# The stretch between threshold search and expert products: signs by ScalarE and TensorE, folds over experts, tile tables on VectorE, earlier gathers

### What is the reference?

```python
def ffn(x, gate_w, experts):                 # x: [8, 4096, 512], already with attention added
    y = layernorm(x)
    gates = sinkhorn(y @ gate_w)             # 8 rounds, [8, 4096, 8 experts]
    gate_values, routed_idx = top_k(gates.T, 4096 // 8)
    hard = (gate_values > 0.5)
    gate_values = hard + gate_values - gate_values
    routed = take_along_axis(y, routed_idx)
    out_e = (routed @ experts) * gate_values
    out = zeros_like(y); out[routed_idx] = out_e
    return x + out
```

### Which lines change?

ScalarE computes the sign of threshold minus gate on the transposed gates in four quarters, TensorE transposes these 16-bit signs back, and ScalarE copies them from PSUM; VectorE compares the signs with zero, where it compared the gates with the threshold. Two reductions over the 8 experts become three pairwise operations each. `et_i` comes from one comparison and one product on TensorE in place of GpSimd's chain of fourteen operations, and VectorE makes `oh_t`. GpSimd's memset and its first scatters move to the start of the search. GpSimd gathers as soon as the first indices are copied, ahead of its wait for the whole table. All of the experts' remainder products are spread over the Sinkhorn rounds, from the first one on. (Lines of context are left out in part.)

```diff
...
@@ -197,8 +196,9 @@
         dest = sb("dest", [P, B], F32)
-        et_f = sb("et_f", [P, 2, TABLE], F32)
-        et_c = sb("et_c", [P, TABLE], F32)
+        et_c = sb("et_c", [P, TABLE], F16)
+        first_w = sb("first_w", [P, 1], F16)
+        start_p = sb("start_p", [P, 1], F32)
         et_i = sb("et_i", [P, TABLE], I32)
@@ -209,6 +209,8 @@
         win_b = y_w[:, 0:(B - 1) * P // 2].bitcast(F16).rearrange("p (b l) -> p b l", l=P)
+        sign_w = work_b[:, 0:KX // 2].bitcast(F16)
+        sign = work_b[:, KX // 2:KX].bitcast(F16)
         oh_t = work_c[:, 0:B * TABLE // 2].bitcast(F16).rearrange("p (b n) -> p b n", b=B)
...
@@ -446,23 +451,11 @@
             pool.wait_ge(s_el, X * CH)
+            pool.wait_ge(s_gc, 4)
             nc.gpsimd.memset(big[:, half:half + (AHEAD + 4) * E], 0.0).then_inc(s_zero, 1)
             nc.gpsimd.memset(idx_s[:, :], int(EMPTY)).then_inc(s_zero, 1)
             pool.wait_ge(s_zero, 2)
-            pool.wait_ge(s_place, 1)
-            nc.gpsimd.memset(et_f[:, 0], 0.0).then_inc(s_et, 1)
-            for j in range(1, X):
-                nc.gpsimd.tensor_scalar(et_c[:, :], iota_t[:, :], start[:, j:j + 1], None, ALU.is_ge).then_inc(s_et, 1)
-                pool.wait_ge(s_et, 2 * j)
-                nc.gpsimd.tensor_tensor(et_f[:, j % 2], et_f[:, (j + 1) % 2], et_c[:, :], ALU.add).then_inc(s_et, 1)
-                pool.wait_ge(s_et, 2 * j + 1)
-            nc.gpsimd.tensor_copy(et_i[:, :], et_f[:, (X - 1) % 2]).then_inc(s_table, 1)
-            for b in range(B):
-                ins = nc.gpsimd.tensor_scalar(oh_t[:, b], iota_t[:, :], dest[:, b:b + 1], None, ALU.is_equal)
-            ins.then_inc(s_dest, 1)
@@ -477,8 +470,6 @@
                 pool.wait_ge(s_st[i], NPAIR // 2 * 16)
-            pool.wait_ge(s_table, 3)
-            nq = pool.value_load(nq_i[0:1, 0:1], min_val=1, max_val=TILES // 4)
@@ -488,6 +479,8 @@
                 gather(j)
+            pool.wait_ge(s_table, 3)
+            nq = pool.value_load(nq_i[0:1, 0:1], min_val=1, max_val=TILES // 4)
             with pool.Fori(0, TILES // (AHEAD * RB)) as block_of_rounds:
@@ -609,7 +602,7 @@
             expert_high(1)
-            for j in range(X - 1):
+            for j in range(X):
                 expert_rest(j)
@@ -636,7 +629,25 @@
-            expert_rest(X - 1)
+            w = HT * P // 4
+            def copy_signs(q):
+                act.wait_ge(s_sgT, q + 1)
+                nc.scalar.activation(sign.rearrange("p (r h q c) -> p q h r c", h=2, q=4, c=HT // 4)[:, q],
+                                     bank[1 + q][:, 0:w].rearrange("p (h r c) -> p h r c", h=2, c=HT // 4),
+                                     ACT.Copy).then_inc(s_sgc, 1)
+            act.wait_ge(s_cand, BITS + 2)
+            for q in range(4):
+                nc.scalar.activation(sign_w[:, q * w:(q + 1) * w], gT[:, q * w:(q + 1) * w], ACT.Sign,
+                                     bias=cand[0:2 * BX].bitcast(F32), scale=-1.0).then_inc(s_sg, 1)
+                if q > 0:
+                    copy_signs(q - 1)
+            copy_signs(3)
+            act.wait_ge(s_etp, 1)
+            nc.scalar.activation(et_i[0:1, :], bank[7][0:1, 0:TABLE], ACT.Copy).then_inc(s_table, 1)
@@ -883,6 +894,8 @@
             chain(V.tensor_reduce(win_s[:, :], win_f[:, :], AX.X, ALU.add))
+            chain(V.tensor_single_scalar(first_w[:, :], win_s[:, :], 0.0, ALU.is_equal))
+            chain(V.tensor_tensor(first_w[:, :], first_w[:, :], mask_a[:, 0:1], ALU.is_gt))
             chain(V.scalar_tensor_tensor(tok_v[:, :], tok_i[:, :], 0.0, tok_i[:, :], ALU.is_ge, ALU.add))
@@ -915,10 +928,9 @@
             V.tensor_scalar(junk, gT, c_f, -CAP / 2, ALU.is_gt, ALU.add, accum_out=cnt[0:T2]).then_inc(s_cnt, 1)
-            V.tensor_scalar(spread[0:BX, 0], ones1[0:BX, :], c_f[0:BX], None, ALU.mult)
             dve.wait_ge(s_tot, BITS + 2)
             chain(V.tensor_scalar(need1[0:BX], total1[0:BX], -1.0 / SLOPE, None, ALU.mult))
-            V.tensor_scalar(spread[0:BX, 1], ones1[0:BX, :], need1[0:BX], None, ALU.mult).then_inc(s_cnt, 1)
+            V.tensor_scalar(spread[0:BX, :], ones1[0:BX, :], need1[0:BX], None, ALU.mult).then_inc(s_cnt, 1)
...
@@ -948,18 +957,20 @@
-            (above, equal), (prefix, low), (flag, chosen) = f16(Bw), f16(Cw), f16(A)
+            above, equal = lg16[:, 0:KX], lg16[:, KX:2 * KX]
+            (prefix, low), (flag, chosen) = f16(Cw), f16(A)
             for j in range(X):
                 V.tensor_scalar(rows3(flag)[:, :, j], by_row(G)[:, :, j], 0.5, 2.0 * (j + 1), ALU.is_gt, ALU.add)
             dve.wait_ge(s_tot, BITS + 3)
-            chain(V.tensor_copy(thr_need[:, :, :], bank[5][:, 0:2 * BX].rearrange("p (a r) -> p a r", a=2)))
-            chain(V.tensor_tensor(rows3(equal), by_row(G), of_row3(thr_need[:, 0]), ALU.is_equal))
+            V.tensor_copy(need[:, :], bank[5][:, 0:BX])
+            dve.wait_ge(s_sgc, 4)
+            chain(V.tensor_single_scalar(equal, sign, 0.0, ALU.is_equal))
             chain(V.tensor_tensor_scan(prefix, one1[:, :].to_broadcast([P, KX]), equal, 0.0, ALU.mult, ALU.add))
             starts(prefix)
-            V.tensor_tensor(rows3(above), by_row(G), of_row3(thr_need[:, 0]), ALU.is_gt)
-            chain(V.scalar_tensor_tensor(lim[:, :], prev[:, :], 1.0, thr_need[:, 1], ALU.add, ALU.add))
+            V.tensor_single_scalar(above, sign, 0.0, ALU.is_lt)
+            chain(V.scalar_tensor_tensor(lim[:, :], prev[:, :], 1.0, need[:, :], ALU.add, ALU.add))
             dve.wait_ge(s_sum, ROUNDS + 1)
@@ -968,8 +979,16 @@
             chain(V.tensor_tensor(chosen, chosen, flag, ALU.mult))
-            chain(V.tensor_reduce(m_max[:, :].rearrange("p (b t) -> p b t", b=B),
-                                  chosen.rearrange("p (b j t) -> p b t j", b=B, j=X), AX.X, ALU.max))
+            def over_experts(a, tmp, out, op):
+                n = X * TB // 2
+                a, tmp = a.rearrange("p (b c) -> p b c", b=B), tmp[:, 0:B * n].rearrange("p (b c) -> p b c", b=B)
+                chain(V.tensor_tensor(tmp, a[:, :, 0:n], a[:, :, n:2 * n], op))
+                chain(V.tensor_tensor(a[:, :, 0:n // 2], tmp[:, :, 0:n // 2], tmp[:, :, n // 2:n], op))
+                chain(V.tensor_tensor(out.rearrange("p (b t) -> p b t", b=B), a[:, :, 0:TB], a[:, :, TB:2 * TB], op))
+            over_experts(chosen, low, m_max[:, :], ALU.max)
             active, prefix = f16(Bw)
@@ -1012,12 +1031,14 @@
             chain(V.tensor_reduce(dest[:, :], sel[:, :].rearrange("p (j b) -> p b j", j=X), AX.X, ALU.add))
-            V.tensor_scalar(dest[:, :], dest[:, :], win_s[:, :], None, ALU.add).then_inc(s_place, 1)
+            V.tensor_scalar(dest[:, :], dest[:, :], win_s[:, :], None, ALU.add)
+            chain(V.tensor_tensor(win_f[:, :], start[:, :], mask_a[:, :], ALU.mult))
+            chain(V.tensor_reduce(start_p[:, :], win_f[:, :], AX.X, ALU.add))
+            V.tensor_scalar(et_c[:, :], iota_t[:, :], start_p[:, :], None, ALU.is_ge).then_inc(s_cmp, 1)
             places = A
             chain(V.tensor_tensor(rows2(places), rows2(prefix), of_row(lim[:, :]), ALU.add))
             chain(V.tensor_tensor(places, places, active, ALU.mult))
-            chain(V.tensor_reduce(row.rearrange("p (b t) -> p b t", b=B),
-                                  places.rearrange("p (b j t) -> p b t j", b=B, j=X), AX.X, ALU.add))
+            over_experts(places, Cw, row, ALU.add)
@@ -1044,6 +1065,10 @@
                                     ALU.mult).then_inc(s_oh, 1)
+                if b == 1:
+                    for b_t in range(B):
+                        ins = V.tensor_scalar(oh_t[:, b_t], iota_t[:, :], dest[:, b_t:b_t + 1], None, ALU.is_equal)
+                    ins.then_inc(s_dest, 1)
                 if b > 1:
@@ -1264,8 +1289,7 @@
                 nc.tensor.matmul(bank[0][:, 0:BX], ones1[:, :], part[:, :], start=True, stop=True).then_inc(s_sum, 1)
-                if r > 0:
-                    expert_rest(r - 1)
+                expert_rest(r)
@@ -1296,19 +1320,32 @@
             nc.tensor.matmul(bank[5][0:T2, 0:1], pair[0:T2, 0:T2], cnt[0:T2], start=False, stop=True).then_inc(s_tot, 1)
+            def signs_to_tokens(q):
+                pe.wait_ge(s_sg, q + 1)
+                o = bank[1 + q][:, 0:HT // 4 * P].rearrange("p (n c) -> p c n", c=HT // 4)
+                for c in range(HT // 4):
+                    t = q * (HT // 4) + c
+                    ins = nc.tensor.matmul(o[:, c], sign_w[0:T2, t * P:(t + 1) * P], ident16[0:T2, 0:T2], start=True, stop=True)
+                ins.then_inc(s_sgT, 1)
+            signs_to_tokens(0)
+            signs_to_tokens(1)
             pe.wait_ge(s_cand, BITS + 2)
             pe.wait_ge(s_cnt, BITS + 2)
             nc.tensor.matmul(bank[5][0:T2, 0:1], pair[0:T2, 0:T2], cnt[0:T2], start=True, stop=True).then_inc(s_tot, 1)
+            signs_to_tokens(2)
+            signs_to_tokens(3)
             pe.wait_ge(s_cnt, BITS + 3)
-            for a in range(2):
```

(18 more changed lines are left out.)

### What did one profiled run look like?

One profiled execution on the slowest core, in us unless ns is written; L12 is line 12 of the kernel. 1 busy time (PEld: TensorE's weight loads), 2 busy tenths in 40 slices (PEclk: granted clock), 3 DMA queues, 4 the chain that ended last, 5 costly groups with the idle time before them and its releaser, 6 DMA issues.

```text
span 1206.0 us, 25862 instructions
## 1 busy us (share of the span) xinstructions
PE 968.0 (80%) x7748; PEld 709.1 (59%) x7749; DVE 1034.2 (86%) x2135; ACT 722.9 (60%) x1823; POOL 626.1 (52%) x1097
## 2 busy tenths in 40 slices
PE   7999999999999999998426542121659999999995
PEld 6988888888888888886112221111535555555552
DVE  5999999999999999998899977898757777777774
ACT  3567777777777777777713345402635555555552
POOL 7876656566666656662000000015936666666664
PEclk9999999999999999999867865565679999999998
DMA  5547777676777767674822100000024555545541
GB/s 176 150 136 246 245 237 249 230 249 226 248 242 243 248 229 247 228 252 183 334 84 70 35 0 0 0 1 0 1 70 160 168 166 166 163 164 171 169 148 48
DMA packets 59320, 192.41 MB, mean 160 GB/s; under 512 B 10462, under 2 KB 10462, under 8 KB 59232
## 3 DMA queue, kind: packets, MB, share of 16 engines
q1 hardware_dynamic: 42912, 143.30, 35.7%
q0 software_dynamic: 16320, 47.98, 12.1%
HBM read 103.43 MB, written 93.32 MB: 163 GB/s over the span
## 4 chain that ended last, share of the span: by engine, by line
DVE 49%; PE 24%; issue 12%; POOL 9%; ACT 3%; POOLq 1%; DMA 1%; SPq 0%; DVEq 0%; ACTq 0%
DVE y_pair L747 10%; DVE stats L737 10%; DVE big L758 9%; DVE qkv L751 4%; POOL big L484 3%; PE bank L1350 2%; PE q_banks L1372 2%; PE q_banks L1373 2%; PE q_banks L1374 2%; PE bank L1372 2%; PE bank L1374 2%; PE bank L1373 2%; PE bank L1157 2%; DVE mvx L742 2%; POOL qT L464 2%
## 5 line engine op out<-in xcount | busy, mean ns | idle before, releaser
L1171 PE MATMUL q_banks<-w_hi,y_pair 128*128 128x200 f16 x1024 | 258.7, 253 | 4.6 <-DVE g_lo L771 4.0
L1172 PE MATMUL q_banks<-w_lo,y_pair 128*128 128x200 f16 x1024 | 258.0, 252 | 0.0
L1173 PE MATMUL q_banks<-w_hi,y_pair 128*128 128x200 f16 x1024 | 258.0, 252 | 0.0
L545 ACT ACTIVATE squares<-big,mvx 128x512 f16<-128x512 f32 x256 | 186.2, 729 | 65.8 <-DVE big L758 65.8
L395 POOL TENSOR_SCALAR y<-big,nm,rs 128x512 f32<-128x512 f32 x256 | 194.7, 768 | 14.0
L538 ACT ACTIVATE y_pair<-bank 128x512 f16<-128x512 f32 x256 | 152.8, 597 | 65.5 <-PE bank L1157 65.5
L747 DVE TENSOR_TENSOR y_pair<-bank,y_pair 128x512 f16<-128x512 f32 x256 | 174.7, 682 | 10.5 <-ACT y_pair L538 10.2
L737 DVE BATCH_NORM_STATS2 stats<-big 128x6 f32<-128x512 f32 x256 | 174.8, 684 | 0.0
L1157 PE MATMUL bank<-ident,y 128*128 128x128 f32 x1024 | 155.2, 275 | 1.6 <-POOL y L395 1.3
L1157 PEld LDWEIGHTS bank<-ident,y 128*128 128x128 f32 x1024 | 126.2, 141 | 47.0 <-POOL y L395 3.2
L473 POOL DMA_INDIRECT out_dram<-big,idx_s x100 | 102.5, 1025 | 70.8 <-issue 70.8
(11 more groups left out here) (262 smaller groups left out, 2496.5 us busy)
## 6 DMA issues: line engine op xcount, KB each, us to landing
big<-in_L_attn_x_dram SPq DMA_DIRECT2D x128, 512.0 KB, 4.4
out_dram<-big SPq DMA_DIRECT2D x128, 512.0 KB, 2.9
big<-in_L_ffn_experts_dram SPq DMA_DIRECT2D x8, 1024.0 KB, 5.5
big<-out_dram,idx_g POOLq DMA_INDIRECT x104, 3.4
out_dram<-big,idx_s POOLq DMA_INDIRECT x100, 2.8
big<-in_L_attn_wo_dram SPq DMA_DIRECT2D x2, 128.0 KB, 2.9
big<-in_L_attn_wq_dram SPq DMA_DIRECT2D x1, 128.0 KB, 2.7
big<-in_L_attn_wk_dram SPq DMA_DIRECT2D x1, 128.0 KB, 3.0
```

The costliest lines, as they stand in the source:

```text
L545: nc.scalar.activation(squares[:, k % 4], xr[:, m % RING, i], ACT.Square, bias=mvx[:, k, 0:1], scale=-1.0, accum_out=ssq1[:, k:k + 1]).the ...
L1171: nc.tensor.matmul(o, y_hi[:, k % 4, f], w_hi[:, c, w], start=c == 0, stop=False)
L1172: nc.tensor.matmul(o, y_hi[:, k % 4, f], w_lo[:, c, w], start=False, stop=False)
L1173: ins = nc.tensor.matmul(o, y_lo[:, k % 4, f], w_hi[:, c, w], start=False, stop=c == CH - 1)
```

### How long did it take before?

| | |
|---|---|
| median of 3 runs | 1206.34 us |
| profiled execution: its time, its span | 1207.77 us, 1206.0 us |
| busy share PE, DVE, ACT, POOL | 80%, 86%, 60%, 52% |
| 777 to 836 us: DVE, ACT, PE, POOL busy | 52.81, 2.39, 9.92, 14.57 us; granted clock 0.56 |
| 836 to 887 us: DVE, ACT, PE, POOL busy | 38.35, 31.48, 29.37, 37.78 us; granted clock 0.70 |
| 900 to 1206 us: DVE, ACT, PE, POOL busy | 221.26, 170.94, 290.97, 196.44 us; granted clock 0.98 |
| L961, compare gates with threshold (128x2048 f32 to f16) | 3.83 us |
| L975, eight compares of 128x256 f16 | 1.18 us together |
| L946, the CAST of 128x63, the second time | 0.21 us |
| L627, ScalarE, copy of 128x512 from PSUM, one of four | 0.57 us |
| first two experts' high parts (L603), start and length | 599.48, 602.18 us; 1.91 us each |
| L1266, first and second round's sum, start | 607.04, 620.07 us |
| L1045, product of 128x640 f16: first three, last ones | 1.10, 1.09, 1.09; 0.48 us |

### Faster or slower?

Change in run time: -1.7%.

The changed kernel takes 1185.62 us (median of 4 runs, 1185.36 to 1186.91) against 1206.83 for the kernel before (4 runs, 1205.66 to 1208.68): ratio 0.9825, 95% interval 0.981 to 0.9841, or 21.2 us by the medians. The two profiled spans differ by 22.4 us (1206.0 and 1183.6).

A forecast was written before the change was run, and what follows sets the result against it. VectorE was taken to carry the path almost alone, busy 52.8 of 59 us from 777 to 836. Gains of 10.5 + 8 + 3.3 = 22 us, up to 1.5 more, gave 1183.5 us, range 1178 to 1190; faster 0.97.

The forecast's parts named there:

- between search and places: VectorE's serial chain from the search's end to the places of windows: 10.5 us gone in sum.
- the window batches: After the places: one-hots moved to VectorE and no GpSimd beside it, 8 us net, limited by TensorE's half clock.
- the gathers: First gather needs only its indices, not the table's rest and a register load: 3.3 us earlier.
- small operations: Small operations such as L1023 and the spread: up to 1.5 us more gain, beyond the 22 us sum.
- the earlier products of the experts' remainders: Products moved one round earlier find their first expert ready at 601.4 us, before the first sum at 607.
- The comparisons: Two threshold comparisons behind the search, 3.85 and 3.83 us, become 0.6 to 1.2 each on 16-bit signs: about 6 gone.
- The CAST that stood beside GpSimd's memset: Between search and places: CAST of 2.31 us took 0.21 elsewhere, so 2.1 gone if the early memset delays nothing.
- the strongest way to the other side: GpSimd's memset and scatter issues slow VectorE through the 65 us search, signs arrive late: gains eaten, about 1210 us.
- Folds for the strided reductions: Between search and places: two reductions of 3.57 and 3.63 us become folds of some 1.5 and 2.3: 3.4 gone.
- The stall of 7.7 us: Window batches: GpSimd's one-hots end at 869.8 and hold VectorE for 7.7 us; on VectorE they cost about 1.3.
- the slow operations beside GpSimd: First window batches: without GpSimd beside VectorE, slow operations go (L1045 at 1.1 us against 0.48), worth some 2 us.
- The expert loop moves as a whole: The expert loop behind the gathers is unchanged, so it starts and ends earlier by the whole gain.

### Why was the prediction right, and where its steps were off?

The forecast was 1183.5 us, 22 to 23.5 us faster, with a range of 1178 to 1190; measured were 1185.62 us and 21.2 us by the medians, a gain of 1.75%, under 2% but clear of the runs' scatter. The forecast's terms add up a little otherwise than it wrote: 10.7 us between search and places (written 10.5), 8.4 for the window batches (written 8) and 3.3 for the gathers make 22.4. The traces also give 22.4 us, in part by luck: 11.5 us up to the first window operation, 9.0 in the window batches, 2.65 for the gathers and 0.1 to the first expert product, less 0.8 us lost in the expert loop. The gathers were put 0.65 us too high and the loss was not in the sum; small operations, of which the forecast allowed up to 1.5 us more, made up for both.

**The main cause.** Two things make most of the gain. One is GpSimd's chain for the tile tables, 14 operations for the experts of the tiles and then 8 comparisons (one-hots) that tell to which tile a window of places belongs. It ran beside VectorE, slowed it, was held up by it and ended after it was needed: with that whole chain put back alone, the kernel took 1193.39 us, 7.8 over the changed kernel, and in its trace (the slowest execution, 1196.93 us) VectorE stood 8.68 us in one wait. The other is VectorE's own serial chain behind the search, where two float32 comparisons of 3.8 us became 0.7 us each: with the comparisons put back alone it took 1190.67 us, 5.0 over by the medians and 6.6 by the trace from the end of the search. The early gathers add 2.5 us (1188.14 us without them). The rest is read from the traces alone: 3.0 us for the folds and 2.1 for the CAST. No run put the folds back, nor the earlier products of the experts' remainders; the search's first count starts at 712.1 us before and 712.0 after, so the latter cost nothing, as forecast.

**The comparisons: about 6 us gone, right.** Comparing 16-bit signs in place of float32 gates saved 3.85 + 3.83 - 0.68 - 0.69 = 6.3 us in VectorE's chain. The signs were ready at 786.0, as VectorE finished its flags.

**The CAST that stood beside GpSimd's memset: 2.1 us, right.** It fell from 2.31 to 0.21 us. With the memset moved over the scan, the CAST took 0.58 us in the profiled execution and ended with the memset; that kernel took 1188.83 us by the median, and where its other executions, at 1188.0 to 1189.7 us, lose time is not shown. At the start of the search, where the change put it, the memset costs nothing that shows: the search's loop, from its first count to the first full count, took 65.45 us before, 65.60 after, and 65.68 with the memset moved out of it again. So the strongest way to the other side, a search slowed by GpSimd and late signs, did not come about.

**Folds for the strided reductions: 3.4 us forecast, 3.0 measured.** The second fold, in float32, gave 1.07 us, not 1.3. The operations took what was forecast (together 1.41 us in 16 bits and 2.34 in float32, forecast 1.5 and 2.3); left out was the pause of about 0.1 us behind each operation, three in place of one.

**Window batches: 8 us forecast, 9.0 measured, with one step wrong.** From the first window operation to the copy of the first indices VectorE took 47.31 us before and 38.31 after. The stall of 7.7 us was seen, and so were the slow operations beside GpSimd (the first four half batches went from 11.80 to 9.12 us without the one-hots: 2.7 us, forecast 2). But the stall was put down to the one-hots, as if their move to VectorE removed it. With the one-hots back on GpSimd alone there was no stall and the kernel took 1183.87 us, no slower than with them on VectorE. With only the chain for the experts of the tiles back on GpSimd there was none either (1188.88 us). It took both, one after the other: the chain for the experts pushed the one-hots beside VectorE's window batches, and there one of the eight stayed under way for 12.71 us, until 0.8 us after VectorE had run out of work, where the four behind it took 1.01 us each. On VectorE the one-hots cost 1.75 us, not 1.3.

**Contention was priced only in part.** The forecast had 2 us for the early window batches. With only the chain for the experts on GpSimd, and no wait for it anywhere, the kernel took 1188.88 us, 3.3 over: besides 2.5 us in the first window batches, 1.9 us in the operations on the places ahead of them. In the kernel before, that second loss was smaller (0.1 us in the product ahead of the second reduction and 0.55 in the integer operations behind it), and the strided one-tensor reduction took 3.73 us with its pause, where the float32 fold takes 2.66 alone and 3.81 beside GpSimd's chain. So the second fold gained only because that chain was gone.

**Gathers 3.3 us earlier: right in kind, 2.65 measured.** The first gather still starts 1.16 us after the copy of its indices begins; the sum had taken about 0.5.

**"The expert loop moves as a whole": wrong by 0.8 us.** The first expert product came 23.2 us earlier, the end 22.4. Behind the first transposes the loop starts at 1.2 GHz in both kernels (granted clock 0.50); TensorE's granted clock rose to 1.00 2.5 us after the first product before and 4.2 after. In the other kernels profiled the stretch was 2.9 us (only the chain for the experts back on GpSimd) to 4.65 (gathers waiting for the whole table again), so it is not a property of one edit. By the Trainium skill, "TensorE: Matmul & The Clock Gate", section "Part 1: The HAM clock gate", the moment at which a kernel's products pass from the lower to the higher level varies from run to run; the spread of 2.5 to 4.65 us over these traces agrees, but no two of them are of the same kernel, so chance and edit aren't told apart here.

### What carries over to other kernels?

When an engine's late result stalls the path, look at what stands ahead of it in its own queue, and at single durations, not only at their sum: here either part of GpSimd's chain could leave and the stall was gone, and one instruction of 12.71 us told that VectorE held it up. Price a helper engine by what it takes from its neighbour as well as by its waits; the chain for the experts, for which nobody waited, still cost 3.3 us, while the one-hots cost nothing. And a first user that needs eight entries should wait for those eight, not for the table.

### What did the runs show of the hardware?

- The same eight GpSimd comparisons of 128x296 took 23.3 us before the change and 22.15 with the whole chain put back, both beside VectorE's window batches, but 11.95 us when they ran earlier, beside VectorE's two-input operations and folds in float32. In both slow cases one of the eight took 12.7 us, begun while VectorE worked without a pause and ended 0.8 us after VectorE's last operation; the next ones, while VectorE waited, took 1.01 us each. VectorE's product of 128x640 took 1.09 to 1.10 us beside GpSimd's chain for the experts and 0.71 beside the first one-hots, but 0.48 beside the one that took 12.7 us, as without GpSimd. By the Trainium skill, "SBUF — State Buffer", section "SBUF: two separate sides", VectorE and GpSimd share a port pair under an exclusive lock that also holds between a VectorE operation with two SBUF inputs and a GpSimd operation that reads SBUF. The slowdowns of both engines agree with that; why the windows' operations locked a one-hot out for so long, and those ahead of them did not (2.66 us at most), isn't shown.
- A GpSimd memset of 5.22 us was recorded as 6.42 when it started while VectorE was in a run of one-tensor operations, and a CAST behind them ended with it, within 0.05 us. By the same page and section of the Trainium skill, "whichever … starts first gets the pair for the whole instruction". The CAST, which ran behind the memset's start, agrees; the comparison ahead of it kept its 0.67 us although the memset is recorded as started 0.6 us earlier, so there it agrees only if the memset began its work later than its record says, which no run shows.
- VectorE's counting operations of the search, which write out an accumulator, stayed at 1.28 us each with the memset beside them. The Trainium skill, "SBUF — State Buffer", section "Who interferes with whom", excepts that form from those that can contend, and the trace agrees.
- Comparing a contiguous 16-bit tile with a constant took 0.68 us for 2048 elements per partition; the same comparison of float32 gates in strided order with a broadcast threshold took 3.8 us.
